# A decoder on one core: the chain from the gated feed-forward to the next sequence's first attention, rearranged

**Trace summary.** How to read it: one execution, slowest core, us unless ns; L and a number is a source line. 1 busy time by engine, 2 the same in 40 slices (tenths; PEclk the granted TensorE clock), 3 DMA queues, 4 the chain that set the end, 5 groups by cost and what they waited for, 6 DMA issues and landing times.

```text
span 3105.2 us, 50667 instructions
## 1 busy us (share of the span) xinstructions
PE 2298.2 (74%) x17470; PEld 1851.3 (60%) x17470; DVE 2176.1 (70%) x4306; ACT 1065.5 (34%) x2004; POOL 592.5 (19%) x666
## 2 busy tenths in 40 slices
PE   3677788867666778886776787788667677788775
PEld 2556566656455656665655576666555566666663
DVE  5575788867746578886765657887675566788776
ACT  2322344422421244442242224444223223444314
POOL 2010322221011122221100212222110112222220
PEclk8688899988777889998877789999887788999988
DMA  6001589840000168983000108998100012899600
GB/s 227 0 1 53 118 158 164 155 92 1 1 15 10 44 139 157 172 155 64 1 1 15 53 17 162 163 168 139 37 1 1 14 53 56 160 169 170 117 1 14
DMA packets 658406, 251.37 MB, mean 81 GB/s; under 512 B 613082, under 2 KB 633946, under 8 KB 657370
## 3 DMA queue, kind: packets, MB, share of 16 engines
q1 hardware_dynamic: 653978, 243.79, 40.2%
q10 hardware_dynamic: 4160, 4.19, 0.4%
HBM read 52.87 MB, written 10.49 MB: 20 GB/s over the span
## 4 chain that ended last, share of the span: by engine, by line
PE 29%; issue 25%; DVE 22%; DMA 12%; ACT 6%; POOL 4%; DVEq 2%; SPq 1%; ACTq 0%; POOLq 0%
DMA l_ptb<-l_phb 6%; PE ps L233 6%; PE ps L235 5%; PE ps L234 5%; DMA l_pts<-l_phs 4%; DVE nmax L1361 3%; POOL d_pn L969 2%; DVE l_phb L1367 1%; DVE l_k L1416 1%; PE ps L1549 1%; DVE l_q L1420 1%; PE ps L1265 1%; DVE l_phs L1367 1%; ACT l_q L1327 1%; DVE xn L284 1%
## 5 line engine op out<-in xcount | busy, mean ns | idle before, releaser
L1361 DVE TENSOR_REDUCE nmax<-ps 128x1 f32<-128x1024 f32 (+7 forms) x512 | 383.0, 749 | 19.3 <-PE ps L1249 17.3
L1470 POOL CAST l_phb<-l_pb 128x1024 f16<-128x1024 f32 (+3 forms) x256 | 240.4, 939 | 668.9 <-ACT l_pb L1312 342.0
L1312 ACT ACTIVATE l_pb<-ps,nmax 128x1024 f32<-128x1024 f32 (+3 forms) x256 | 244.7, 956 | 275.3 <-DVE nmax L1361 274.6
L1247 PE MATMUL ps<-l_k,l_q 128*128 128x512 f32 (+3 forms) x768 | 317.0, 413 | 24.6 <-ACT l_ps L1312 24.2
L1367 DVE TENSOR_TENSOR l_phb<-l_pb,l_phb 128x1024 f16<-128x1024 f32 (+3 forms) x256 | 288.0, 1125 | 26.1 <-POOL l_phb L1470 24.2
L1248 PE MATMUL ps<-l_k,l_q 128*128 128x512 f32 (+3 forms) x768 | 269.3, 362 | 0.0
L1265 PE MATMUL ps<-l_v,l_ptb 128*128 128x64 f16 x4992 | 195.1, 196 | 50.7 <-DMA l_ptb<-l_phb 50.5
L1265 PEld LDWEIGHTS ps<-l_v,l_ptb 128*128 128x128 f16 x4992 | 174.5, 100 | 84.9 <-DMA l_ptb<-l_phb 56.3
L1470 POOL CAST l_phs<-l_ps 128x128 f16<-128x128 f32 (+3 forms) x256 | 129.4, 506 | 302.0 <-DMA l_pts<-l_phs 163.4
L233 PE MATMUL ps<-xTh,l_w 128*128 128x512 f32 x256 | 123.7, 483 | 85.2 <-DVE l_q L1420 50.4
L1247 PEld LDWEIGHTS ps<-l_k,l_q 128*128 128x128 f32 x768 | 155.0, 202 | 43.3 <-ACT l_ps L1312 29.9
(11 more groups left out here) (360 smaller groups left out, 6256.5 us busy)
## 6 DMA issues: line engine op xcount, KB each, us to landing
l_k<-xn SPq DMA_DIRECT2D x128, 256.0 KB, 4.0
l_w<-l_wqk_s SPq DMA_DIRECT2D x32, 512.0 KB, 4.9
l_wv<-l_wv_s SPq DMA_DIRECT2D x16, 512.0 KB, 6.5
xin<-in_x SPq DMA_DIRECT2D x4, 1024.0 KB, 5.4
m_w<-in_m_w SPq DMA_DIRECT2D x8, 512.0 KB, 4.3
m_w<-in_m_w SPq DMA_DIRECT2D x4, 1024.0 KB, 8.7
l_wo<-in_l_wo SPq DMA_DIRECT2D x16, 256.0 KB, 5.2
l_ptb<-l_phb SPq DMA_TRANSPOSE x256, 4.1
```

The costliest lines, as they stand in the source:

```text
L1247: pe.matmul(s[:, c0:c1], q, L["l_k1"][:, h, c0:c1], start=True, stop=False)
L1312: s.activation(l_numer(k)[:, 0:n], l_banks(k)[:, 0:n], ACT.Exp, bias=nmax[:, k % 4:k % 4 + 1], accum_out=lsum[:, h, k % NT:k % NT + 1]).th ...
L1361: v.tensor_reduce(nmax[:, k % 4:k % 4 + 1], l_banks(k)[:, 0:n], AX.X, ALU.max, negate=True).then_inc(q_["max"], 1)
L1470: g.tensor_copy(l_parts(k)[:, 0:cols], l_numer(k)[:, 0:cols]).then_inc(q_["hi"], 1)
```

**Timings so far.**

| what | value |
|---|---|
| median of 3 runs | 3104.9 us (3096.24 to 3106.45) |
| profiled execution | 3107.13 us, its span 3105.2 us |
| busy, TensorE / VectorE / ScalarE / GpSimd | 74% / 70% / 34% / 19% |
| second hand-over, 1543.30 to 1661.70 (118.40 us) | TensorE 83.78, VectorE 71.95, ScalarE 47.77, GpSimd 4.28 us busy, granted clock 0.72 |
| its part 1607.00 to 1629.00 (22.00 us) | TensorE 15.50, VectorE 11.98, ScalarE 7.94 us busy, granted clock 0.63 |
| opening chain: end of a half's clamped angles (L664) to the end of its low parts (L669) | 101.96 to 104.83 us |

**Reference program.**

```python
q = tanh(x @ W_charge.T + b_charge)[..., 0]
phi_c = mags * q[..., None] ** arange(ORDER + 1)          # ORDER = 4
shell = x @ W_shell.T + b_shell
shell = shell / max(norm(shell), 1e-12)
proj = shell @ omega.T + rff_bias
phi_s = concat([cos(proj), sin(proj)]) * rff_scale
phi = (phi_c[..., :, None] * phi_s[..., None, :]).reshape(b, n, -1) @ W_combine.T
logits = where(causal, phi @ phi.T * T / temp, -inf)
out = (softmax(logits) @ (x @ W_v.T + b_v)) @ W_out.T + b_out
# cross attention 1: k = context @ W_k, v = context @ W_v, softmax(q k) v @ W_o + b_o
# last feed-forward: bitlinear(silu(bitlinear(x, w_gate)) * bitlinear(x, w_up), w_down)
x = x + L0_attn(ln(x)); x = x + L0_xattn(ln(x), ctx, mask); x = x + L0_ffn(ln(x))
x = x + L1_attn(ln(x)); x = x + L1_xattn(ln(x), ctx);       x = x + L1_ffn(ln(x))
```

**Change tried.** In each hand-over and in the opening chain:
- `x_pe_kv`, the context keys and values, runs ahead of the feed-forward, after cross attention 2 of the sequence before, into banks 0 and 1 (opening: ahead of the pieces).
- GpSimd adds the value bias to `xin` in place and waits for no store; the attention's `finish` reads `xin` and writes `x`, and only its first one waits for the store.
- `x_pe_u` and its copies move from the end of the chain behind the first attention's first scores.
- The values move to pieces 5 and 7, the combinations use banks 0 to 3 as well, and their sum on VectorE goes by halves, as products and sums over four tiles at once.
- VectorE's layer norm of the new input runs ahead of the first hidden tile; ScalarE's pieces come one step later, ahead of the step's next activation; TensorE's pieces come behind `down(t)`.

```diff
@@ -418,7 +418,7 @@
                     score(k + 3)
                 hook("end", k)
 
-        def att_a(s, at, bl, base, src, hooks={}):
+        def att_a(s, at, bl, base, src, ahead, hooks={}):
             n_bl = len(bl)
 
             def exp(k):
@@ -442,6 +442,7 @@
                         s.copy(at.pt_[:, k % 2, j0 * P:j1 * P], ps[:, 4 + j0 // 4, 0:(j1 - j0) * P]).then_inc(at.s["eva"], 1)
 
             exp(0)
+            ahead()
             exp(1)
             for k in range(n_bl):
                 copy_out(k)
@@ -450,7 +451,7 @@
                 if k in hooks:
                     hooks[k]()
 
-        def att_v(v, at, bl, base, scale_rows, finish, hooks={}):
+        def att_v(v, at, bl, base, scale_rows, finish, ahead, hooks={}):
             n_bl = len(bl)
 
             def maximum(k):
@@ -508,9 +510,6 @@
             elif t == 2:
                 pe.wait_ge(s_lo, ln_done(b, 0))
                 for g in range(2):
-                    f_pe_value(pe, b, g)
-                for g in range(2):
-                    pe.wait_ge(a_sem["va"], b * 4 + g + 1)
                     for u in range(4):
                         tok = slice((4 * g + u) * P, (4 * g + u + 1) * P)
                         o = ps[:, 6 + g, u * 66:(u + 1) * 66]
@@ -524,71 +523,78 @@
                         last = pe.transpose(ps[:, 6 + g, u * P:(u + 1) * P], A["a_shn"][:, 4 * g + u, :], idf[:])
                     last.then_inc(a_sem["st"], 1)
             elif t == 4:
-                pe.wait_ge(a_sem["stl"], b * 2 + 2)
-                for g in range(2, 4):
-                    f_pe_value(pe, b, g)
                 for g in range(2):
-                    pe.wait_ge(a_sem["va"], b * 4 + g + 3)
+                    pe.wait_ge(a_sem["stl"], b * 2 + 2)
                     cols = slice(g * HALF, (g + 1) * HALF)
                     last = mm3(pe, ps[:, 6 + g, :], om_h[:], om_l[:], A["a_shTh"][:, cols], A["a_shTl"][:, cols], True, True)
                     last.then_inc(a_sem["pr"], 1)
             elif t == 5:
-                pe.wait_ge(a_sem["u"], b * 2 + 2)
-                x_pe_kv(pe, C0, b)
+                for g in range(2):
+                    pe.wait_ge(a_sem["u"], b * 2 + g + 1)
+                    f_pe_value(pe, b, g)
             elif t == 6:
-                for u in range(NT):
-                    tok = slice(u * P, (u + 1) * P)
+                pe.wait_ge(C0.s["kvT"], b * 2 + 2)
+                for u in range(6):
                     if u % 4 == 0:
                         pe.wait_ge(a_sem["ph"], b * 2 + u // 4 + 1)
-                    if u < 2:
-                        pe.wait_ge(C0.s["kvT"], b * 2 + u + 1)
-                    else:
-                        pe.wait_ge(a_sem["ya"], b * NT + u - 1)
-                    last = mm3(pe, ps[:, 6 + u % 2, 0:ORDERS * COMB], A["a_phh"][:, tok], A["a_phl"][:, tok], wc_h[:], wc_l[:], True, True)
-                    last.then_inc(a_sem["y"], 1)
+                    if u >= 4:
+                        pe.wait_ge(a_sem["va"], b * 4 + u - 3)
+                    f_pe_comb(pe, u)
             elif t == 7:
-                pe.wait_ge(a_sem["ya"], b * NT + NT)
+                for u in (6, 7):
+                    pe.wait_ge(a_sem["ya"], b * NT + u - 5)
+                    f_pe_comb(pe, u)
+                for g in (2, 3):
+                    pe.wait_ge(a_sem["ya"], b * NT + g + 1)
+                    f_pe_value(pe, b, g)
                 x_pe_m(pe, C0, b)
-            else:
-                pe.wait_ge(C0.s["ml"], b + 1)
-                pe.wait_ge(a_sem["phd"], b + 1)
                 for g in range(2):
+                    pe.wait_ge(a_sem["phd"], b * 2 + g + 1)
+                    pe.wait_ge(a_sem["ya"], b * NT + 5 + g)
                     for u in range(4):
                         last = pe.transpose(ps[:, 6 + g, u * P:(u + 1) * P], A["a_phi"][:, 4 * g + u, :], idf[:])
                     last.then_inc(a_sem["pt"], 1)
+            else:
                 pe.wait_ge(a_sem["qs"], b * 2 + 2)
-                x_pe_u(pe, C0, b)
+
+        def value_bank(g):
+            return 6 + g if g < 2 else g
+
+        def comb_bank(u):
+            return (0, 1, 2, 3, 6, 7, 0, 1)[u]
 
         def f_pe_value(pe, b, g):
             for u in range(2):
                 tok = slice((2 * g + u) * P, (2 * g + u + 1) * P)
-                o = ps[:, 6 + g % 2, u * D:(u + 1) * D]
+                o = ps[:, value_bank(g), u * D:(u + 1) * D]
                 for c in range(DC):
                     last = mm3(pe, o, xTh[:, c, tok], xTl[:, c, tok], wvo_h[:, c, :], wvo_l[:, c, :], c == 0, c == DC - 1)
             last.then_inc(a_sem["v"], 1)
 
+        def f_pe_comb(pe, u):
+            tok = slice(u * P, (u + 1) * P)
+            mm3(pe, ps[:, comb_bank(u), 0:ORDERS * COMB], A["a_phh"][:, tok], A["a_phl"][:, tok],
+                wc_h[:], wc_l[:], True, True).then_inc(a_sem["y"], 1)
+
         def a_pe(pe, b):
+            def context_values():
+                x_pe_u(pe, C0, b)
+                pe.wait_ge(C0.s["ml"], b + 1)
+
             att_pe(pe, AT0, bl0, b, lambda h: A["a_qs"], lambda h: A["a_k1"], lambda h: A["a_k2"],
-                   lambda h, j: A["a_v"][:, j, :], {("pv", 0): lambda: pe.wait_ge(C0.s["ul"], b + 1)})
+                   lambda h, j: A["a_v"][:, j, :], {("turn", 0): context_values, ("pv", 0): lambda: pe.wait_ge(C0.s["ul"], b + 1)})
 
         def f_a(s, b, t):
 
-            if t in (0, 1):
-                ln_a(s, b, 0, (2 * t, 2 * t + 1))
-            elif t == 2:
-                s.wait_ge(s_ws, 64)
-                for g in range(2):
-                    f_a_value(s, b, g)
-            elif t == 3:
+            if t in (1, 2):
+                ln_a(s, b, 0, (2 * t - 2, 2 * t - 1))
+            elif t == 4:
                 for g in range(2):
                     s.wait_ge(a_sem["st"], b * 2 + g + 1)
                     s.copy(A["a_shTh"][:, g * HALF:(g + 1) * HALF], ps[0:SHELL, 6 + g, :]).then_inc(a_sem["sth"], 1)
                 s.wait_ge(a_sem["shv"], b * 2 + 2)
                 s.activation(A["a_q"][:], A["a_sh"][:, :, 64], ACT.Tanh).then_inc(a_sem["q"], 1)
-            elif t == 4:
-                for g in range(2, 4):
-                    f_a_value(s, b, g)
-            elif t == 5:
+            elif t == 6:
                 for g in range(2):
                     cols = slice(g * HALF, (g + 1) * HALF)
                     s.wait_ge(a_sem["u"], b * 2 + g + 1)
@@ -598,25 +604,31 @@
                     s.activation(A["a_phs"][:, cols], A["a_r"][:, cols], ACT.Sin, bias=cosb[:], scale=coss[:]).then_inc(a_sem["sin"], 1)
                     s.wait_ge(a_sem["sin"], b * 2 + g + 1)
                     s.copy(A["a_phh"][:, cols], A["a_phs"][:, cols]).then_inc(a_sem["phh"], 1)
-                x_a_kv(s, C0, b)
-            elif t == 6:
-                for u in range(NT):
-                    s.wait_ge(a_sem["y"], b * NT + u + 1)
-                    s.copy(A["a_y"][:, u, :], ps[:, 6 + u % 2, 0:ORDERS * COMB]).then_inc(a_sem["ya"], 1)
+                for g in range(2):
+                    f_a_value(s, b, g)
             elif t == 7:
+                for u in range(6):
+                    f_a_comb(s, b, u)
+            elif t == 8:
+                for u in (6, 7):
+                    f_a_comb(s, b, u)
+                for g in (2, 3):
+                    f_a_value(s, b, g)
                 x_a_m(s, C0, b)
-            else:
                 for g in range(2):
                     cols = slice(g * HALF, (g + 1) * HALF)
                     s.wait_ge(a_sem["pt"], b * 2 + g + 1)
                     s.copy(A["a_k1"][:, cols], ps[:, 6 + g, :]).then_inc(a_sem["k1"], 1)
                 s.wait_ge(a_sem["k1"], b * 2 + 2)
                 s.copy(A["a_qs"][0:64, :], f32(A["a_k1"][0:64, :])).then_inc(a_sem["qs"], 1)
-                x_a_u(s, C0, b)
 
         def f_a_value(s, b, g):
             s.wait_ge(a_sem["v"], b * 4 + g + 1)
-            s.copy(A["a_v"][:, 2 * g:2 * g + 2, :].rearrange("p t d -> p (t d)"), ps[:, 6 + g % 2, :]).then_inc(a_sem["va"], 1)
+            s.copy(A["a_v"][:, 2 * g:2 * g + 2, :].rearrange("p t d -> p (t d)"), ps[:, value_bank(g), :]).then_inc(a_sem["va"], 1)
+
+        def f_a_comb(s, b, u):
+            s.wait_ge(a_sem["y"], b * NT + u + 1)
+            s.copy(A["a_y"][:, u, :], ps[:, comb_bank(u), 0:ORDERS * COMB]).then_inc(a_sem["ya"], 1)
 
         def f_v(v, b, t):
 
@@ -669,18 +681,10 @@
                     v.tensor_tensor(A["a_phl"][:, cols], A["a_phs"][:, cols], f32(A["a_phh"][:, cols]), ALU.subtract).then_inc(a_sem["ph"], 1)
             elif t == 7:
                 v.wait_ge(a_sem["q"], b + 1)
-                for m in range(ORDERS - 2, -1, -1):
-                    for u in range(NT):
-                        if m == ORDERS - 2:
-                            v.wait_ge(a_sem["ya"], b * NT + u + 1)
-                        src = A["a_y"][:, u, (m + 1) * COMB:(m + 2) * COMB] if m == ORDERS - 2 else A["a_acc"][:, u, :]
```

(68 more changed lines are left out.)

**Estimate beforehand.** One chain of short operations passing from engine to engine was taken to bound the hand-overs. Three hand-overs at 21.5 us (64.5) plus 13 us in the opening chain gave 77 us less: 3028 us, range 3000 to 3058 us.

**After the run.** The kernel now needs 2.4% less time.

The changed kernel took 3027.69 us (median of 4 runs, 3022.0 to 3030.93), the kernel before 3102.79 us (median of 4, 3096.24 to 3106.45). The ratio is 0.9758, with a 95% interval of 0.9734 to 0.9783: about 75 us less, and within 1 us of the forecast 3028 us. The profiled execution took 3030.93 us.

What follows compares the result with a forecast made beforehand.

Steps and rivals of the forecast that it cites:

- No engine is full, the chain sets the time: Hand-overs: TensorE busy 83.78 of 118.40 us, VectorE 71.95; one chain of short operations passing between engines bounds them.
- The keys count 6 us of their 10.3: Context keys, 10.3 us on the chain, cost about nothing behind cross attention 2; sines and angle split take some back.
- The values count 4 us: Two of four value banks hold the chain 3 us, the others alike; moved beside sines and combination, 4 of 6 us gained.
- TensorE's queue at the end: End of the chain: some of the values' 6 us comes back there, so 4 us are counted.
- The loss that the forecast feared most: ScalarE's pieces ahead of the activation and TensorE's behind `down`: eight steps wait 3 us longer, 72 us in three hand-overs; 3115 us.
- The layer norm of the new input only changes its place: VectorE's layer norm in each hand-over only moves; no gain was counted for it.
- The end gives 11.5 us: Queries to first scaled scores: scores need about 1.4 us, scaling begins near 1654 instead of 1666.50; 12.5 us minus 1 for copies.
- The sum: 6 + 4 + 11.5 = 21.5 us per hand-over, 64.5 us for three; with the opening's 13 us, 77 us.
- The opening: Opening chain, with no store to wait for: 6 + 4 + 3 = 13 us less.

**Why the prediction was right, and which of its steps were not.**

The main cause of the gain is that the context keys and values of cross attention 1 left the chain that leads through each hand-over from one sequence to the next. With this one move made in the kernel before, the time fell from 3112.13 to 3070.44 us (ratio 0.9874), some 40 of the change's 75 us. With it alone undone in the changed kernel, the ratio rose from 0.9758 to 0.9839, which is 25 us. So it is a third to a half of the gain. The second part, by the traces, is the end of the chain, from the last query copy to the first scaled score tile: 8.4 us in each of three hand-overs. Its two moves, undone one at a time, cost nothing in the times (ratios 0.9739 and 0.9758); undone together they weren't run.

- **No engine is full, the chain sets the time: right.** The forecast said that a chain of short operations bounds a hand-over. A hand-over shrank from about 127 us to between 100 and 108 us, while VectorE stayed at 75 us busy. TensorE's busy time in it fell by 13 to 17 us, about what moved out of it, the keys and the value products.
- **The keys count 6 us of their 10.3, because the sines that ran beside them take the rest back: too small.** Moved alone in the kernel before, the keys gave 11.9, 10.8 and 10.9 us per hand-over and 8.2 us in the opening; put back alone, they cost 8.6 us behind the angles. The sines could take back 2.0 us at most: in the kernel before they ended at 1617.66, the keys had begun at 1615.62, and then ScalarE stood idle for 7.94 us until the keys were there. 2 to 3 us of the gain came ahead of the keys' old place, where in the kernel before the same matmuls took 23.47 us at a granted clock of 0.76 and with the keys moved 20.85 us at 0.86. The clock has two levels, 1.2 and 2.4 GHz, and 0.76 or 0.86 is a mean over both. The Trainium skill, "TensorE: Matmul & The Clock Gate", section "Part 1: The HAM clock gate (the "warmup" mystery)", says that an idle array falls to the lower level and a busy one gets the higher. The scores of the first tile, behind the loop's turn, agree: 2.18 us at 0.50 after 8.06 us of idle time, 1.23 us at 1.00 with the value products put back ahead of them. The keys' move is not explained by it, since between the keys and the faster stretch the clock was 0.65 in both kernels; what raised it stays open.
- **The values count 4 us: probably too large, and not tried alone.** A hand-over gained 22.2 us. The keys' 8.6, the layer norm's 4.2 and the end's 8.4 leave 1 us for the values with all the rest, and nothing if the keys are taken at the 11.2 us that they gave alone. The places show both sides: from the last shell vector to the angles' low parts it took 33.8 us before, 24.7 to 25.9 us with the keys alone moved and 22.0 us after the whole change, so about 3.5 us more; from there to the queries 2 us were lost, about what the forecast had allowed for TensorE's queue at the end. Banks, halves and ScalarE's later step changed in the same stretches and weren't separated. The loss that the forecast feared most, 3 us more in each of the feed-forward's eight steps, isn't seen: up to the last shell vector a hand-over took 51.1 us instead of 55.1.
- **The layer norm of the new input only changes its place, at no gain: wrong by the trace, not by the times.** Put back alone, it made the hand-overs 3.4, 3.2 and 6.1 us longer in the one traced execution, and the first shell vectors came 44.5 to 45.4 us after the start instead of 40.2 to 42.5. The ratio was 0.9761 against 0.9758.
- **The end gives 11.5 us, as value products, store and bias no longer stand between queries and first scores: too large by 3.** It gave 7.5, 7.0 and 10.6 us. The wait for store and bias went as forecast. But the first score was expected right behind the queries, and in two of three hand-overs the turn of the loop comes between: 4.6 us on TensorE, against 0.28 us in the one that doesn't jump back. Moving TensorE's wait for the queries behind the turn took the gap to 0.05 us and 2.9 us off the end; then VectorE began 4.06 us after the queries, by its own turn as I read it, which no run tested. Before the change TensorE's turn had been hidden under 3.8 us of value products and the wait for the store. The first scores also took 2.18 us in all three, at a granted clock of 0.50, where 1.4 were forecast.
- **The sum.** 6 + 0 + 4 + 11.5 = 21.5 us per hand-over was forecast; 8.6 + 4.2 + 1 + 8.4 = 22.2 us was found. The split is one of several, as the parts depend on each other. The total came out right because the keys and the layer norm, sized too small, made up for the values and the end. The opening, the chain ahead of the first sequence, gave 19.1 us where 13 were forecast; 8.2 us came with the keys alone, and single executions put its end up to 4 us apart where its chain was the same. Against that stand 10 us in the stretches between first scaled tile and next quantization, within the scatter of single executions there (2526 to 2539 us over eight profiles). The closeness of 3027.69 to 3028 us is luck in part.

**What to carry to other kernels.**

On a chain that passes between engines with none of them full, look first for a block that needs nothing from the chain, and for an engine's idle stretch ahead of it: such a block can be worth nearly its whole length, even when small work ran beside it: here 8.6 to 11.9 us for 10.3. Check when the work beside it ends before you subtract it. Two ends of a chain that finish within a microsecond of each other give little when one is removed: here store and bias, back alone, cost 0.6 us where the loop turned and 4.5 us where it didn't. Put a wait that stands ahead of a loop's turn behind it; on TensorE that gave 2.9 us per turn. The other engines that the next step needs are worth the same trial, which wasn't made here.

**What the runs showed of the hardware that I had not expected.**

TensorE, waiting ahead of the turn of this long loop, lost 4.6 us to it (854.01 to 858.61), against 0.28 us where the code runs on, and 0.05 us with the wait moved behind the turn. On the other engines the same time is seen, but no run tested its cause: ScalarE stood idle for 3.56 us with no releaser named, and not at all where the code runs on; VectorE for 4.06 us (847.51 to 851.57). With 3.8 us of products queued ahead, TensorE stood idle for 0.23 us in the kernel before, and for 1.04 us in the changed kernel with the products put back, and the first score came no later for them. The Trainium skill, "Advanced Engine Details and Errata", section "Control Flow Timing", gives about 51 ns for a branch, 108 ns with a compare. The measured turn is some 40 times the latter (an estimate from the page's figure), so by that the jump itself can't be the bulk. The same page, "ISA Cache", says that an engine holds few instructions at a time; fetching the start of the loop anew would fit, but no run varied the loop's length, and it stays open.

TensorE's idle time ahead of the scores costs a second time through its clock. The scores of the first tile took 2.18 us at a granted clock of 0.50 (1.2 GHz), behind 8.06 us of idle time with the turn and behind 3.74 us without it. In a hand-over with a turn and the value products put back ahead of them, they took 1.23 us at 1.00 (2.4 GHz). That is why the products, put back, made the stretch from the last query copy to the first scaled tile 1 us shorter there.
